# A transformer layer with windowed attention: even steps beside attention, paired reciprocals, scales spread by a repeated column

**Profiler page.** The page is one execution under the profiler, slowest core; times in us unless marked ns, Lnnn a source line. Parts: engine busy times, 40 slices in busy tenths (PEclk is TensorE's granted clock), DMA queues, the critical chain, the costliest instruction groups (busy, mean ns, idle before and its releaser), DMA issues.

```text
span 403.8 us, 12513 instructions
## 1 busy us (share of the span) xinstructions
PE 345.2 (85%) x4307; PEld 255.5 (63%) x4307; DVE 309.5 (77%) x1021; ACT 226.3 (56%) x611; POOL 168.5 (42%) x163
## 2 busy tenths in 40 slices
PE   0674989989998998999899899899946599997796
PEld 0352758657775865866677586676735488994275
DVE  6964989889898988989898898898975029727762
ACT  1343677766667776676766767766675100135840
POOL 3240436274463737436474562745677600203000
PEclk9998999999999999999999999999975599999999
DMA  8503436547353554445446345434335500000002
GB/s 248 156 19 76 104 73 118 112 97 117 78 118 73 116 116 93 97 92 124 90 87 132 72 105 124 90 76 86 71 64 80 208 2 2 2 0 2 0 28 78
DMA packets 97099, 34.58 MB, mean 86 GB/s; under 512 B 75184, under 2 KB 96816, under 8 KB 97072
## 3 DMA queue, kind: packets, MB, share of 16 engines
q1 hardware_dynamic: 96256, 33.84, 38.6%
q10 hardware_dynamic: 816, 0.39, 0.4%
HBM read 11.67 MB, written 1.05 MB: 31 GB/s over the span
## 4 chain that ended last, share of the span: by engine, by line
PE 43%; DVE 18%; issue 13%; DMA 8%; ACT 8%; SPq 5%; POOL 3%; DVEq 1%; ACTq 1%; POOLq 0%
PE pj L1295 11%; PE pj L1086 8%; PE pj L1093 7%; DMA pt<-ph 6%; PE oo L1125 4%; PE oo L1348 3%; PE tp L1110 3%; DMA wst<-in_L_attn_Wv_dram 2%; DVE k L752 2%; PE ss L1110 2%; DVE ph L776 2%; PE pj L1146 2%; DVE am L682 2%; ACT ge L527 2%; SPq L317 2%
## 5 line engine op out<-in xcount | busy, mean ns | idle before, releaser
L1086 PE MATMUL pj<-xT,wsp 128*128 128x512 f16 x384 | 96.2, 388 | 12.7 <-DVE q L752 6.0
L455 POOL CAST ot<-of 128x512 f32 (+3 forms) x32 | 19.3, 603 | 116.3 <-ACT of L551 116.3
L1086 PEld LDWEIGHTS pj<-xT,wsp 128*128 128x128 f16 x384 | 33.9, 99 | 49.7 <-DVE q L752 7.4
L543 ACT ACTIVATE ph<-tp,ri 128x208 f16<-128x208 f32 x64 | 27.7, 433 | 45.7 <-DVE ri L771 45.7
L1093 PE MATMUL pj<-wsp,xT 128*128 128x128 f16 x768 | 48.3, 220 | 0.8 <-DVE gmn L738 0.5
L1125 PE MATMUL oo<-pt,v 128*128 128x128 f16 (+1 forms) x384 | 43.1, 222 | 5.8 <-DMA pt<-ph 5.8
L1295 PE MATMUL pj<-wo_sp,ot 128*128 128x256 f16 x384 | 44.2, 280 | 4.1 <-POOL ot L458 4.1
L1093 PEld LDWEIGHTS pj<-wsp,xT 128*128 128x128 f16 x768 | 43.9, 98 | 2.5 <-DVE gmn L738 2.2
L543 ACT ACTIVATE ph<-ss,ri 128x208 f16<-128x208 f32 x64 | 27.7, 432 | 30.5 <-DVE ri L771 27.4
L1295 PEld LDWEIGHTS pj<-wo_sp,ot 128*128 128x128 f16 x384 | 38.4, 100 | 9.7 <-issue 4.4
L1125 PE MATMUL oo<-pt,vext 80*128 80x128 f16 (+1 forms) x384 | 43.8, 224 | 0.0
(11 more groups left out here) (149 smaller groups left out, 714.2 us busy)
## 6 DMA issues: line engine op xcount, KB each, us to landing
wo_st<-in_L_attn_Wo_dram SPq DMA_DIRECT2D x1, 2048.0 KB, 11.4
vext<-v SPq DMA_DIRECT2D x32, 64.0 KB, 2.1
wst<-in_L_attn_Wk_dram SPq DMA_DIRECT2D x15, 128.0 KB, 2.3
wst<-in_L_attn_Wq_dram SPq DMA_DIRECT2D x15, 128.0 KB, 2.2
wst<-in_L_attn_Wv_dram SPq DMA_DIRECT2D x15, 128.0 KB, 2.4
vext<-v SPq DMA_DIRECT2D x32, 48.0 KB, 2.0
x_sb<-_attn_hidden_states_dram SPq DMA_DIRECT2D x2, 512.0 KB, 5.3
vext<-v SPq DMA_DIRECT2D x32, 32.0 KB, 2.1
```

The source lines that it names most:

```text
L455: nc.gpsimd.tensor_copy(o[:, 0, :], of[:, quad, lo:512]).then_inc(s_ohi, 1)
L543: nc.scalar.activation(ph[:, t % 4, 0, 0:KEYS], sq[t % 4][:, 0:KEYS], ACT.Copy, scale=ri[:, t % 2:t % 2 + 1]).then_inc(s_hi, 1)
L1086: last = mm(bk[bank], wsp[:, a, lw, m, c, :], xT[:, c, lx, i * 512:(i + 1) * 512], start=n == 0, stop=n == len(passes) - 1)
```

**Starting point.**

| what | value |
|---|---|
| median of 3 runs | 407.9 us (407.43 to 408.35) |
| the profiled execution, its time | 405.41 us |
| its span | 403.8 us |
| TensorE matmul busy | 345.2 us (85%) |
| VectorE busy | 309.5 us (77%) |
| ScalarE busy | 226.3 us (56%) |
| GpSimd busy | 168.5 us (42%) |
| granted clock of TensorE, mean | 0.966 |

**Reference program.**

```python
def attn(h):                               # h: layernorm(x), 1 x 1024 x 256; 16 heads of 128
    q, k, v = (split_heads(h @ W) for W in (Wq, Wk, Wv))
    local = abs(q_pos - kv_pos) < 32
    glob = (q_pos < 16) | (kv_pos < 16)
    mask = where(local | glob, 0, -inf)
    p = softmax(q @ k.T * 128 ** -0.5 + mask)
    return merge_heads(p @ v) @ Wo

def ffn(h):                                # w1, w2: rounded to -1, 0, 1 by their mean size
    w1q, w2q = bit_quant(w1), bit_quant(w2)
    return gelu(h @ w1q.T + b1) @ w2q.T + b2

x = x + attn(layernorm(x))
x = x + ffn(layernorm(x))
```

**Modification.** The steps beside attention are dealt out anew: some blocks are divided over two steps. On TensorE the block now stands in front of the step's PV product. VectorE takes one reciprocal for two tiles at each even step; ScalarE then writes the two rounded tiles together, behind the block's copy, and VectorE the two remainders. The small matmul that spreads three scales over 128 partitions took a vector of ones and a diagonal made by VectorE; it now takes the column of scales, repeated, and the identity. Three small operations on row scales move from VectorE to GpSimd. Some small operations change their step.

```diff
@@ -60,20 +60,20 @@
                (("K1", 0, 6),),
                (("Q0", 0, 6),),
                (("V0", 0, 4),),
-               (("G0", 0, 1),),
-               (("G1", 0, 1),),
-               (("V1", 0, 4),),
-               (("Q1", 0, 6),)),
+               (("G0", 0, 1), ("V1", 0, 1)),
+               (("V1", 1, 4),),
+               (("G1", 0, 1), ("Q1", 0, 2)),
+               (("Q1", 2, 6),)),
               ((("K0", 0, 6),),
                (("K1", 0, 6),),
-               (("PT", 0, 1),),
                (("Q0", 0, 6),),
-               (("OG", 0, 1), ("OG", 1, 2)),
-               (("V0", 0, 4),),
-               (("V1", 0, 4),),
-               (("Q1", 0, 6),)))
-
-    LASTB = ((), (), (("PT", 0, 1),), (), (("OG", 0, 1), ("OG", 1, 2)), (), (), ())
+               (("PT", 0, 1), ("V0", 0, 2)),
+               (("V0", 2, 4), ("OG", 0, 1)),
+               (("OG", 1, 2), ("V1", 0, 2)),
+               (("V1", 2, 4), ("Q1", 0, 3)),
+               (("Q1", 3, 6),)))
+
+    LASTB = ((), (), (), (("PT", 0, 1),), (("OG", 0, 1),), (("OG", 1, 2),), (), ())
     PARTS = {"K": 6, "Q": 6, "V": 4, "G": 1, "P": 1, "O": 2}
 
     def order(beside):
...
@@ -340,7 +339,7 @@
                     if s == 2 and loads:
                         sp.wait_ge(s_wsp, p * 2 + a + 2)
                         load(p * 2 + a + 3, 1 - a)
-                    if projects and s in (4 + 2 * a, 7):
+                    if projects and s in (4 + a, 7):
                         outside(s == 7, 1 - a, vs(p, a, 0))
 
             sp.wait_ge(s_z, 3)
@@ -377,6 +376,14 @@
                 nc.gpsimd.affine_select(out=m[:, :], in_=m[:, :], compare_op=ALU.not_equal, fill=1.0, base=0,
                                         pattern=[[-1, P]], channel_multiplier=1).then_inc(s_id, 1)
 
+            def rowscales(h, a):
+
+                pool.wait_ge(s_inv, h * 5 + 2)
+                pool.sem_inc(s_due[1], 1)
+                nc.gpsimd.tensor_scalar(rw[:, a, MQ:], rinv[:, a, MQ:], WS, None, ALU.mult).then_inc(s_inv, 1)
+                nc.gpsimd.tensor_scalar(rw[:, a, MK:MK + 1], rinv[:, a, MK:MK + 1], -WS, None, ALU.mult).then_inc(s_inv, 1)
+                nc.gpsimd.tensor_copy(invv[:, bass.ds(h, 1)], inv[:, a, MV:MV + 1]).then_inc(s_inv, 1)
+
             def split(h, a, projected):
                 pool.wait_ge(s_inv, h * 5 + 5)
                 if projected is None:
@@ -469,8 +476,12 @@
             split(1, 1, None)
 
             def pair(p):
-                phase(p, 0, lambda: split(p * 2 + 2, 0, blk(p, 0, 0)))
-                phase(p, 1, lambda: split(p * 2 + 3, 1, blk(p, 1, 0)))
+                phase(p, 0, lambda: nexthead(p * 2 + 2, 0, blk(p, 0, 0)))
+                phase(p, 1, lambda: nexthead(p * 2 + 3, 1, blk(p, 1, 0)))
+
+            def nexthead(h, a, projected):
+                rowscales(h, a)
+                split(h, a, projected)
 
             def firstoutputweights():
                 pool.wait_ge(s_womx, NPAIR + 4)
@@ -531,7 +542,7 @@
                 b = t % 2
                 act.wait_ge(s_tt, n + 1)
                 if wait:
-                    act.wait_ge(s_rc, n - 1)
+                    act.wait_ge(s_rc, n - t % 2)
                 nc.scalar.activation(sq[t % 4][:, 0:KEYS], sq[t % 4][:, 0:KEYS], ACT.Exp, bias=mn[:, b:b + 1],
                                      scale=-1.0, accum_out=rs[:, b:b + 1]).then_inc(s_ex, 1)
 
@@ -553,8 +564,6 @@
             def phase(p, a, beside, follows):
                 names = order(beside)
                 for s in range(ST):
-                    if s + 1 < ST or follows:
-                        high(*((p, a, s + 1) if s + 1 < ST else (p + a, 1 - a, 0)))
                     if s == 0:
 
                         blockhi(blk(p, a, 0) - 1, 1, "Q1", a)
@@ -563,15 +572,20 @@
                             act.wait_ge(s_s, unit(p, a, 1))
                         if name == "V0":
                             act.wait_ge(s_pv, unit(p, a, 0) + 2)
+                            if a == 1:
+                                act.wait_ge(s_og, p + 1)
                         i = names.index(name)
                         blockhi(blk(p, a, i), i % 2, name, 1 - a, p)
+                    if s % 2 == 0:
+                        high(p, a, s)
+                        high(p, a, s + 1)
                     if s + 2 < ST or follows:
                         exp(*((p, a, s + 2) if s + 2 < ST else (p + a, 1 - a, s + 2 - ST)))
                     if s == 4 + LAG:
                         outcopy(p, a, 0)
                     if s == LAG and not (p is 0 and a == 0):
                         outcopy(p - 1 + a, 1 - a, 1)
-                    if a == 0 and s == ST - 1:
+                    if a == 1 and s == 0:
 
                         act.wait_ge(s_gm, p * 4 + 4)
                         nc.scalar.activation(ge[:, :], ge[:, :], ACT.Exp, bias=gb[:, :], scale=scg[:, 1:2],
...
@@ -688,15 +700,12 @@
                     dve.wait_ge(s_wt, 2 * h + 1)
                     V.tensor_reduce(m3[:, a, 0:1], rows, AX.X, ALU.max).then_inc(s_wm, 1)
                 elif i == 1:
-                    dve.wait_ge(s_wm, 4 * h + 2)
+                    dve.wait_ge(s_wm, 3 * h + 1)
                     V.tensor_scalar(m3[:, a, 1:2], m3[:, a, 0:1], TINY, None, ALU.max).then_inc(s_wm, 1)
                 elif i == 2:
-                    dve.wait_ge(s_wm, 4 * h + 3)
+                    dve.wait_ge(s_wm, 3 * h + 2)
                     V.tensor_scalar(m3[:, a, 2:3].bitcast(I32), m3[:, a, 1:2].bitcast(I32), 0x7F800000, None,
                                     ALU.bitwise_and).then_inc(s_wm, 1)
-                elif i == 3:
-                    dve.wait_ge(s_wm, 4 * h + 4)
-                    V.tensor_scalar(dg[:, a, :], identf[0:3, 0:3], m3[:, a, 2:3], None, ALU.mult).then_inc(s_wm, 1)
                 elif i == 4:
                     dve.wait_ge(s_wt, 2 * h + 2)
                     V.reciprocal(rinv[:, a, :], line).then_inc(s_inv, 1)
@@ -711,8 +720,6 @@
                 broad(i, h, h, oo[0][0:3, h * P:(h + 1) * P], oo[1][:, h * 3:h * 3 + 3])
 
             def loopbroad(i, h, a):
-                if i == 5:
-                    dve.wait_ge(s_wsp, h - 1)
                 broad(i, h, a, sq[2][0:3, 2 * P:3 * P], sq[0][:, 2 * P:2 * P + 3])
 
             def scorescale(a, h):
@@ -765,10 +772,9 @@
 
             def reciprocal(p, a, t):
                 n = unit(p, a, t)
-                b = t % 2
-                dve.wait_ge(s_ex, n + 1)
-                dve.wait_ge(s_hi, n)
-                V.reciprocal(ri[:, b:b + 1], rs[:, b:b + 1]).then_inc(s_rc, 1)
+                dve.wait_ge(s_ex, n + 2)
+                dve.wait_ge(s_hi, n + 1)
+                V.reciprocal(ri[:, :], rs[:, :]).then_inc(s_rc, 2)
 
             def low(p, a, t):
                 n = unit(p, a, t)
...
@@ -834,11 +838,8 @@
                         lastscales(i)
 
                 for s in range(ST):
-                    if s + 1 < ST or follows:
-                        reciprocal(*((p, a, s + 1) if s + 1 < ST else (p + a, 1 - a, 0)))
-                    if s == 1:
-                        prepares(2)
-                        prepares(3)
+                    if s % 2 == 0:
+                        reciprocal(p, a, s)
                     if s + 2 == ST and follows:
                         dve.wait_ge(s_sc, p * 2 + a + 2)
                     if s in (0, 2):
@@ -847,27 +848,30 @@
                         prepares(0 if s == 0 else 4)
                     if s + 2 < ST or follows:
                         least(*((p, a, s + 2) if s + 2 < ST else (p + a, 1 - a, s + 2 - ST)))
-                    if s + 1 < ST or follows:
-                        low(*((p, a, s + 1) if s + 1 < ST else (p + a, 1 - a, 0)))
-                    if s == 2:
-                        prepares(5)
-                    if a == 1 and s == 0:
-
-                        dve.wait_ge(s_ge, p + 2)
-                        V.reciprocal(gri[:, :], grs[:, :]).then_inc(s_gr, 1)
                     if s == 0:
                         blocklo(p, a, 1, "Q1", a, n=blk(p, a, 0) - 1)
                     for name in ended(beside[s - 1]) if s else ():
                         blocklo(p, a, names.index(name), name, 1 - a)
                     if s == 0:
                         prepares(1)
+                    if s % 2 == 0:
+                        low(p, a, s)
+                        low(p, a, s + 1)
+                    if s == 0:
+                        prepares(2)
+                    if s == 2 and not splits:
+                        prepares(5)
+                    if a == 1 and s == 1:
+
+                        dve.wait_ge(s_ge, p + 2)
+                        V.reciprocal(gri[:, :], grs[:, :]).then_inc(s_gr, 1)
                     if s == 5 and follows and (p is not LAST - 1 or a == 0) and p is not LAST:
                         largest(1 - a, (p + a) * 48 + 96)
                     if p is LAST - 1 and a == 1 and s in (5, 7):
                         if s == 5:
```

(48 more changed lines are left out.)

**Effect.** Slower: a run takes 3.6% more time than it did.

The changed kernel takes 422.69 us where the kernel before takes 408.12 us (medians of four runs each, made together): 1.0356 times as long, with an interval of 1.0333 to 1.038. It is slower by 14.6 us. One of its four runs, 429.72 us at a lower granted clock than the others, is left out of the ratio. The profiled execution took 421.56 us.

What follows compares the result with a forecast made beforehand. The prediction took TensorE to bound attention, VectorE close behind. Some 0.7 us of waits gone less 0.3 us of new ones made 0.4 us a head, times 16 is 6.4 us: 401.5 us, between 394 and 409 us.

Steps and rivals of the forecast that it cites:

- TensorE sets the pace, with VectorE close behind: Attention: over 42 us TensorE is busy 39.82 us and bounds it; VectorE, 37.54 us, releases most of its waits.
- VectorE's relief: VectorE in attention: loses reciprocals and scalings, 1.3 us a head by durations, about 0.7 us by distances between starts.
- PV's wait for the DMA: Attention on TensorE: the projection block now stands before the PV that waits for the transposing DMA; no size given.
- 0.7 us a head off TensorE's waits: Attention blocks waiting for VectorE to clear a bank: of 0.8 us a head, some 0.7 us go.
- the term for new waits: Attention: divided blocks ask for banks sooner, 0.5 us in one or two places of each head pair, 0.3 us a head.
- the two halves of OG now fall in different steps: Attention on TensorE: global outputs no longer fall in one step while the next block is short; no separate size.
- the short PT: Attention: behind the short global transposes a divided block meets VectorE before its bank is cleared, estimated at 0.5 us.
- the place in front of PV: Attention on TensorE: the projection block goes before the PV that waits for the transposing DMA; no separate size.
- The forecast's rival (414 us): Attention: banks free later; early requests cost 1.5 us a pair, lose 12 us, win 6 us; slower had chance 0.19.
- One head takes 16.7 us: Attention: the same weight maximum starts at 203.95 and 220.64 us, so sixteen heads are about 267 us.

**Why the prediction was wrong.**

The main cause is the combination of two parts of the change: the new dealing of the blocks (some divided so that a step holds two, the transposes PT of the global queries one step later), and the block placed in front of PV. With the paired reciprocals and new scales in all four kernels:

| | block behind PV | block in front of PV |
|---|---|---|
| old dealing, one block a step | 406.70 us (ratio 1.0003) | 401.01 us (0.9871) |
| new dealing, some blocks divided | 406.57 us (0.9983) | 422.69 us (1.0356) |

The new dealing costs nothing with the block behind PV and 21.7 us with the block in front. The front place gains 5.7 us on the old dealing and costs 16.1 us on the new. The kernel before took 406.65 to 408.12 us beside these runs; by the ratios, which allow for that, the 21.7 us are some 20 us and the 16.1 us some 15 us.

Division and PT's later step were not separated within the new dealing. With PT late, the blocks undivided and the global outputs OG right behind PT, the kernel took 417.6 us in front of PV (ratio 1.0248) and 412.69 us behind it (1.0176). So one block a step is not enough: whole blocks in an order that makes OG wait for the copy of PT (up to 1.7 us in the one and 1.3 us in the other, from 117 to 242 us) lose as well. With PT late in both, dividing costs 5 us in front of PV and gains 6 us behind it.

- The forecast held that TensorE sets the pace, with VectorE close behind, and the runs agree. VectorE's relief alone (286.9 us busy in place of 309.5 us, blocks and places as before) left the time at 406.70 us. The waits for banks that it removed came back as waits of PV for its DMA, 10.3 us in 200 us in place of 1.5 us, since the paired remainders feed that DMA later. The forecast took PV's wait for the DMA only as one that the block in front would cover, and gave no price to a later DMA.
- The prediction took 0.7 us a head off TensorE's waits. The waits did fall by about that in the changed kernel with the old dealing put back: from 8.5 to 3.7 us in 125 us, about 0.65 us a head. Its time of 401.0 us is near the 401.5 us of the forecast partly by luck: 0.7 us over sixteen heads is 11 us, and the time fell by 5.7 us. Its first pair of heads took 35.41 us by the weight maxima (VectorE makes one a head), in place of 34.46 us before, and VectorE waited 1.63 us there for the DMA that loads the weights. In the kernel as changed the old waits also went, but were more than replaced.
- The step that failed is the term for new waits, where a divided block asks for its bank before VectorE has cleared it: "0.3 us a head", from 0.5 us in one or two places of each pair. The trace of the changed kernel has six such places in a pair (G0 to V1, G1 to Q1, PT to V0, V0 to OG, OG to V1, V1 to Q1), five of 0.57 to 0.82 us and one of 0.2 us: 7.5 us in two pairs, 3.75 us a pair, 1.9 us a head. At OG the bank and its own operand, the copy of PT, come free together. That the two halves of OG now fall in different steps was counted as a gain; each of them has a wait next to it, 0.73 us before the first and 0.72 us behind the second. Only the short PT was looked at; a whole G0 (1.4 us from its start at 228.18 to V1's at 229.58 with the wait, 0.8 us of it work) is just as short against VectorE's minimum and copy. Against the same kernel with the old dealing, a pair is 2.77 us longer, 1.4 us a head.
- The forecast counted the place in front of PV as a gain only. PV was also the filler that gave VectorE 0.33 us to clear the bank. With PV moved back in front of the block, V1's wait fell from 0.57 to 0.22 us and the kernel to 406.57 us.
- The forecast's rival (414 us) named the early bank requests, which are what TensorE waited in, at 1.5 us a pair in place of 3.75 us, but had the copies wrong. It said that banks would come free later. By the order on VectorE they come free earlier, since both remainders now stand behind the block's copy. On the kernel before, whose copy stands behind a remainder of 0.43 us, the new dealing alone took 430.27 us; with the paired order added, still behind PV, 406.57 us. That the order of copies makes this difference is read from the timelines; it was not changed by itself, and the reciprocals and scales changed with it.
- "One head takes 16.7 us" was true of one phase of the pair; a pair took 34.35 us, 17.2 us a head. This shifts the sum by little.
- The clock was left out of the sum. By the spans of the two profiled executions (419.9 and 403.8 us), 3.4 us of the 16.1 us lie before the first of the weight maxima, 8.3 us in the five pairs that follow (180.47 in place of 172.15 us) and 4.4 us behind them. At full clock a pair is 1.22 us longer, which is 6.1 us of the 8.3 us. Two pairs of the change, from 69.52 to 106.48 and to 143.30 us, took 36.96 and 36.82 us in place of 35.57 us, with stretches at a lower clock in each. How much of the 14.6 us is the clock was not isolated.

**What to carry to other kernels.**

- With two banks in turn, count in blocks, not in steps: here a block may start when the block before the last is copied, and a step with two blocks uses up that distance. Put against each request what the copying engine does first, here a minimum that itself waits for this step's scores.
- Work that looks movable in front of a wait may be the filler of another. Moving the block ahead of PV hid 10 us of DMA waits in 200 us, but with the new dealing it made the waits for banks longer: 12.7 us in 125 us in place of 8.1 us.
- Take a bundle of changes apart in both directions: here the bundle lost 3.6%, and the same bundle without the new dealing gained 1.3%.

**What the runs showed of the hardware.**

TensorE's clock fell in attention of the changed kernel though no wait of TensorE from 60 to 260 us was over 1.1 us. In the kernel before, attention ran at a granted clock of 1.00 from 75 to 284 us. In the changed kernel three pairs had a dip behind the steps with the most waits, near 70, 107 and 251 us. The windows view, after, two of the dips:

```profile
248.00:250.00 2.00, 1.41 (x45) 1.31 (x41) 0.97 (x4) 1.03 (x4) 1.74 (x3) 1.00 0.45 98
250.00:252.00 2.00, 1.87 (x18) 1.87 (x19) 1.01 (x3) 0.94 (x4) 1.92 (x2) 0.51 0.46 93
...
106.00:108.00 2.00, 1.38 (x14) 1.38 (x15) 1.50 (x4) 1.08 (x5) 1.92 (x3) 0.67 0.66 128
108.00:110.00 2.00, 2.00 (x25) 2.00 (x24) 0.46 (x3) 0.29 (x1) 1.46 (x1) 0.50 0.23 52
```

Before the dip at 250 us TensorE was busy 1.41 of 2 us at full clock; then the granted clock is 0.51, which is the level of 1.2 GHz in place of 2.4 GHz. The matmuls show it: the half of V1 that starts at 250.13 us takes 1.46 us, the other half at 252.63 us 1.20 us, where half a V block at full clock takes 0.83 us.

```profile
247.40 0.74 PE L1148 MATMUL pj<-ptg,v 128*128 128x16 f16 x24 [0.73 <-DVE ptg L759]
...
250.13 1.46 PE L1095 MATMUL pj<-wsp,xT 128*128 128x128 f16 x12 [0.72 <-DVE v L759]
```

The Trainium skill, "TensorE: Matmul & The Clock Gate", section "What's actually happening", says that the default is the throttled state and that activity of the array releases it. The trace agrees as far as it goes: the dips follow stretches of TensorE with much idle time. But they come in some pairs and not in others of the same program: the pairs from 143 to 250 us ran at 1.00, and at 142 to 144 us, where TensorE was busy 1.27 of 2 us, no dip followed. With the blocks undivided and PT late, one wait of 1.67 us stood before such a dip, and the V1 behind it took 2.72 us.
